# L3's graph attention: one edge pass with a running maximum per sixteen tiles, in place of a maximum pass and a sum pass

## What was changed

L3Max, L3Shift and L3Sum, shown above, go, and one class L3Edges takes their place. A table row gets six more words ahead of its features: a1 as twelve bf16 parts, three per head, which add up to it. L3Edges gathers each tile once and keeps its rows in a ring of 48. The field of target by edge is now a product with bf16 masks: a transposed one-hot less one, made from the stored list of each edge's target for eight tiles in one VectorE operation, times BIG on the diagonal (the away product), and, for each head, a matrix that sums the head's three parts over all targets times the tile's parts, transposed four tiles at a time on TensorE. The reduction runs per tile as before. After sixteen tiles the running maxima (in am, beside a2) are updated, the sixteen tiles' terms are picked with float32 transposed one-hots, and the weights are formed against the maximum so far. The sums of the group's first window are first multiplied by the exponential of the drop from the old maximum to the new one. ScalarE weights each tile's rows, head by head. Everything is one software pipeline over i, in which the sum product of tile k comes at i = k + 36.

In the diff the removed lines of the three old classes are left out, since they stand above in full; lines without a sign stay.

```diff
...
+    def __init__(self, K, table, al, less=None, out=None):
+        self.K, self.table, self.less = K, table, less
         self.n_g = EP // self.G
         self.row = [al(self.G * 64, BF16) for _ in range(2)]
+        self.ohT = out or [al(self.G * 64, BF16) for _ in range(2)]
...
     def vector(self, v, g):
         v.wait_ge(*self.row_in.n(g))
+        if self.less:
+            ins = v.tensor_scalar(self.ohT[g % 2], self.row[g % 2], self.K.lane[:, 0:1], self.less, ALU.is_equal, ALU.subtract)
+        else:
+            ins = v.tensor_scalar(self.ohT[g % 2], self.row[g % 2], self.K.lane[:, 0:1], None, ALU.is_equal)
+        ins.then_inc(*self.made.up)
...
+PW = 6
+CW = PW + AW
...
+        self.sel = W(256, BF16)
+        self.sel1 = W(4)
+        self.identB, self.bigI = W(64, BF16), W(64, BF16)
+        self.wi8, self.wiA = W(EP, I32), W(EP, I32)
...
         for t in range(T):
+            s.wait_ge(*self.parted.n(t // 5 + 1))
+            s.dma_start(K.tabC[t * PT:(t + 1) * PT, :], self.ftv[0:PT, t, 0:CW]).then_inc(*self.tabs.up(t))
...
         v.tensor_copy(self.identB, K.ident)
+        v.tensor_scalar(self.bigI, K.ident, BIG, None, ALU.mult)
         v.memset(self.acc[0:PT, :], 0.0)
+        v.tensor_tensor(self.sel1, K.ident[:, 0:4], K.ident[:, 4:8], ALU.add).then_inc(*own.up)
+        v.wait_ge(*own.all)
+        v.tensor_tensor(self.sel1, self.sel1, K.ident[:, 8:12], ALU.add).then_inc(*own.up)
+        v.wait_ge(*own.all)
+        v.tensor_copy(self.sel.rearrange("p (h e) -> p h e", h=4), self.sel1.unsqueeze(2).broadcast_to([128, 4, 128]))
         self.stats.vector(v)
+        for t in range(T + 4):
+            if t < T:
+                self.normalize(v, t)
+            if t >= 8 and t % 5 == 3:
+                self.part(v, t // 5 - 1)
+
+    def part(self, v, b):
+        own, ts = self.K.own_v, slice(5 * b, 5 * b + 5)
+        a1 = self.ftv[0:PT, ts, PW + D:PW + AW]
+        parts = self.ft.bitcast(BF16).rearrange("p (t c) -> p t c", c=2 * (PW + WA))[0:PT, ts, 0:12]
+        left = self.left.rearrange("p (t h) -> p t h", h=4)[0:PT, ts, :]
+        v.wait_ge(*self.stored.n(5 * b + 5))
+        v.tensor_copy(parts[:, :, 0:4], a1).then_inc(*own.up)
+        v.wait_ge(*own.all)
+        v.tensor_tensor(left, a1, parts[:, :, 0:4], ALU.subtract).then_inc(*own.up)
+        v.wait_ge(*own.all)
+        v.tensor_copy(parts[:, :, 4:8], left).then_inc(*own.up)
+        v.wait_ge(*own.all)
+        v.tensor_tensor(parts[:, :, 8:12], left, parts[:, :, 4:8], ALU.subtract).then_inc(*self.parted.up)
...
+                a.activation(self.ftv[0:PT, t, PW:PW + WA], p, ACT.Copy).then_inc(*self.stored.up)
...
+class L3Edges:
+
+
+    G, RG, RS, RO, SB, FB, TB = 16, 48, 32, 8, 3, 3, 4
+    FIELDS = (3, 4, 6)
 
     def __init__(self, K, proj):
         self.K, self.pr = K, proj
+        W, g, G = K.W, K.g, self.G
         K.w_at, K.g_at = proj.w_end, 0
+        self.n_g, self.n_b = EP // G, (NTE + self.TB - 1) // self.TB
+        self.rows = W(self.RG * CW)
+        self.away = Flipped(K, K.rowsD, W, less=1.0)
+        self.turn = Flipped(K, K.rowsD, W, out=[proj.ft[:, i * 1024:(i + 1) * 1024] for i in range(2)])
...
+    def slot(self, k):
+        return self.rows[:, k % self.RG * CW:(k % self.RG + 1) * CW]
+
+    def terms(self, q, n):
+        at = q * self.G % self.RG
+        return self.rows[:, at * CW:(at + n) * CW].rearrange("p (c w) -> p c w", w=CW)[:, :, PW + D:CW]
+
...
     def gpsimd(self, g):
         K = self.K
         for k in range(NTE):
+            if k >= self.RS and k % self.G == 0:
+                g.wait_ge(*self.copied.n(k // self.G - 1))
             if k >= self.RG:
+                g.wait_ge(*self.summed.n(k - self.RG + 1))
+            g.indirect_dma_start(out=self.slot(k), out_offset=None, in_=K.tabC, in_offset=row_index(K.idxD, k)).then_inc(*self.got.up(k))
 
     def vector(self, v):
+        K, pr, own, G = self.K, self.pr, self.K.own_v, self.G
...
+        for i in range(NTE + 39):
+            r, q, e = i % G, i // G - 1, i // G - 2
+            if i % 8 == 5 and i // 8 < self.away.n_g:
+                g8 = i // 8
+                if g8 >= 2:
+                    v.wait_ge(*self.field.n(8 * (g8 - 1)))
+                self.away.vector(v, g8)
+            k = i - 9
+            if 0 <= k < NTE:
+                c = k % G
                 v.wait_ge(*self.field.n(k + 1))
+                if k >= 2 * G:
+                    v.wait_ge(*self.kept.n(k - 2 * G + 1))
+                v.tensor_reduce(self.tm[k // G % 2][0:PT, 4 * c:4 * c + 4], self.field_bank(k)[0:PT, :].rearrange("p (h e) -> p h e", h=4),
+                                AXX, ALU.max).then_inc(*self.top.up)
+            k = i - 32
+            if 0 <= k < NTE:
+                if k >= self.RO:
+                    v.wait_ge(*self.summed.n(k - self.RO + 1))
+                v.tensor_scalar(self.oh[k % self.RO][:, 0:PT], K.iota[:, 0:PT], K.locD[:, k:k + 1], None, ALU.is_equal).then_inc(*self.oneh.up)
+            if 0 <= e < self.n_g and r == 0:
+                a1 = self.a1[e % 2].rearrange("p (c h) -> p c h", h=4)
+                v.wait_ge(*self.taken.n(e + 1))
+                v.tensor_tensor(two[:, :, 0:4], near[:, :, 0:4], a1, ALU.add)
+                v.tensor_tensor(two[:, :, 4:8], near[:, :, 0:4], near[:, :, 4:8], ALU.add).then_inc(*own.up)
                 v.wait_ge(*own.all)
+                v.scalar_tensor_tensor(out=self.two, in0=self.two, scalar=0.2, in1=self.two, op0=ALU.mult, op1=ALU.max).then_inc(*own.up)
+                if e:
+                    v.wait_ge(*self.expo.n(e))
                 v.wait_ge(*own.all)
+                v.tensor_tensor(rel, two[:, :, 0:4], two[:, :, 4:8], ALU.subtract).then_inc(*own.up)
                 v.wait_ge(*own.all)
+                v.tensor_scalar(self.rel, self.rel, 0.0, None, ALU.min).then_inc(*self.scored.up)
+            if 0 <= q < self.n_g:
+                self.group_vector(v, q, r, at8)
+            k = i - 38
+            if 0 <= k < NTE:
+                at = atA.at(k)
+                rows = pr.acc[0:PT, bass.ds(at, AW)]
+                if k % G == 0:
+                    g = k // G
+                    scale = self.scale[g % 2][0:PT, :]
+                    wide, sums = pr.acc[0:PT, bass.ds(at, D)].rearrange("p (h c) -> p h c", h=4), pr.acc[0:PT, bass.ds(at + D, 4)]
+                    v.wait_ge(*self.scaled.n(g + 1))
+                    if k:
+                        v.wait_ge(*self.added.n(k))
+                    v.tensor_tensor(wide, wide, scale.unsqueeze(2).broadcast_to([PT, 4, 64]), ALU.mult).then_inc(*own.up)
+                    v.tensor_tensor(sums, sums, scale, ALU.mult).then_inc(*own.up)
+                    v.wait_ge(*own.all)
                 v.wait_ge(*self.summed.n(k + 1))
                 if k:
                     v.wait_ge(*self.added.n(k))
+                v.tensor_tensor(rows, rows, K.bank[k % self.SB][0:PT, 0:AW], ALU.add).then_inc(*self.added.up)
         v.wait_ge(*self.added.all)
 
+    def group_vector(self, v, q, r, at8):
+        K, pr, own, G = self.K, self.pr, self.K.own_v, self.G
+        n, c0 = self.tiles(q), q * self.G
+        if r in (5, 8):
+            if q:
+                v.wait_ge(*self.picked.n(q))
+            self.turn.vector(v, 2 * q + (r == 8))
+        if r == 9:
+            if q:
+                v.wait_ge(*self.picked.n(q))
+                v.wait_ge(*self.kept.n(c0))
+            self.first = at8.at(c0)
+            v.tensor_tensor(self.was[0:PT, 0:4], pr.am[0:PT, bass.ds(self.first, 4)], pr.am[0:PT, bass.ds(self.first + 4, 4)], ALU.add).then_inc(*own.up)
+            v.wait_ge(*self.top.n(c0 + n))
+            v.wait_ge(*own.all)
+        if 9 <= r < 13:
+            for j in range(4 * (r - 9), min(4 * (r - 8), n)):
+                k = c0 + j
+                best = pr.am[0:PT, bass.ds((at8.at(k) if j else self.first) + 4, 4)]
+                if k:
+                    v.wait_ge(*self.kept.n(k))
+                v.tensor_tensor(best, best, self.tm[q % 2][0:PT, 4 * j:4 * j + 4], ALU.max).then_inc(*self.kept.up)
+        if r == 13:
+            v.wait_ge(*self.kept.n(c0 + n))
+            v.tensor_tensor(self.was[0:PT, 4:8], pr.am[0:PT, bass.ds(self.first, 4)], pr.am[0:PT, bass.ds(self.first + 4, 4)], ALU.add).then_inc(*own.up)
+            v.wait_ge(*own.all)
+            v.scalar_tensor_tensor(out=self.bent[0:PT, :], in0=self.was[0:PT, :], scalar=0.2, in1=self.was[0:PT, :], op0=ALU.mult, op1=ALU.max).then_inc(*own.up)
+            if q >= 2:
+                v.wait_ge(*self.scaled.n(q - 1))
+            v.wait_ge(*own.all)
+            v.tensor_tensor(self.drop[q % 2][0:PT, :], self.bent[0:PT, 0:4], self.bent[0:PT, 4:8], ALU.subtract).then_inc(*self.dropped.up)
+
     def scalar(self, a):
+        K, G = self.K, self.G
+        a.wait_ge(*self.empty.n(1))
+        for i in range(NTE + 36):
+            r, q, e = i % G, i // G - 1, i // G - 2
+            u = i // self.TB - 1
```

(217 more changed lines are left out.)

103 lines of the change are left out of this document (6 added, 97 removed).

## The computation

```python
x = x + _L3_gnn_ref(_layernorm(x, axis=-1), src, dst, L3_gnn_W, L3_gnn_attn_l, L3_gnn_attn_r)

def _L3_gnn_ref(feat, src, dst, W, attn_l, attn_r):
    n = feat.shape[0]
    ft = (feat @ W.T).reshape(n, HEADS, OUT_DIM)
    a1 = jnp.einsum('nhd,hd->nh', ft, attn_l)
    a2 = jnp.einsum('nhd,hd->nh', ft, attn_r)
    e = jax.nn.leaky_relu(a1[src] + a2[dst], negative_slope=ALPHA)
    m = jax.ops.segment_max(e, dst, num_segments=n)
    ex = jnp.exp(e - m[dst])
    s = jax.ops.segment_sum(ex, dst, num_segments=n)
    a = ex / s[dst]
    msg = ft[src] * a[:, :, None]
    out = jax.ops.segment_sum(msg, dst, num_segments=n)
    out = out.reshape(n, HEADS * OUT_DIM)
    return jax.nn.elu(out)
```

## The kernel as it stood

| | us |
|---|---|
| time before, median of 3 | 6712.4 (6706.54 to 6731.84) |
| the profiled execution's own time | 6741.77 |
| its span in the profile | 6739.9 |
| first gather of L3Max to the last addition of L3Sum, from the trace | 1052 |

### Its profile

One profiled execution on the slowest core, in us unless ns is written; L12 is line 12 of the kernel. 1 busy time (PEld: TensorE's weight loads), 2 busy tenths in 40 slices (PEclk: granted clock), 3 DMA queues, 4 the chain that ended last, 5 costly groups with the idle time before them and its releaser, 6 DMA issues. The chain is left out here.

```text
span 6739.9 us, 92074 instructions
## 1 busy us (share of the span) xinstructions
PE 4687.8 (70%) x21663; PEld 3033.1 (45%) x21663; DVE 3859.5 (57%) x14878; ACT 2184.1 (32%) x7553; POOL 3478.1 (52%) x3744
## 2 busy tenths in 40 slices
PE   3566675747895555638767774787779488788858
PEld 3223333636782222424445553555468233336635
DVE  8676543130005666352468887777641577778875
ACT  0000000212232222301344444444323288874421
POOL 3636665446636666456456663666212366656610
PEclk9786656868995767855689997999879699999978
DMA  1133335546745666113145555777446155564410
GB/s 47 49 94 91 91 92 161 182 138 215 233 157 153 180 179 180 17 45 93 55 140 163 150 148 143 235 235 238 139 149 183 56 172 175 171 154 139 139 42 20
DMA packets 526132, 916.94 MB, mean 136 GB/s; under 512 B 100305, under 2 KB 382880, under 8 KB 517168
## 3 DMA queue, kind: packets, MB, share of 16 engines
q0 software_dynamic: 170800, 477.35, 25.5%
q1 hardware_dynamic: 294378, 305.07, 14.4%
q10 hardware_dynamic: 60438, 128.64, 5.9%
HBM read 739.33 MB, written 171.37 MB: 135 GB/s over the span
## 5 line engine op out<-in xcount | busy, mean ns | idle before, releaser
L999 PE MATMUL bank<-small 128*125 128x256 f32 x1660 | 767.8, 590 | 467.6 <-DVE small L966 235.4
L947 POOL DMA_INDIRECT small<-tabA,idxD x830 | 807.5, 973 | 441.6 <-issue 189.2
L999 PEld LDWEIGHTS bank<-small 128*125 128x125 f32 x1660 | 368.1, 269 | 866.3 <-issue 451.1
L978 DVE TENSOR_TENSOR big<-big,bank 125x256 f32 x830 | 347.2, 418 | 491.7 <-PE bank L999 300.8
L2543 POOL DMA_INDIRECT small<-tabC,idxD x415 | 393.4, 948 | 331.2 <-issue 126.6
L2585 ACT ACTIVATE small<-cst,small 128x128 f32<-128x128 f32 x1660 | 531.9, 388 | 93.4 <-issue 42.6
L2596 PE MATMUL bank<-small 128*125 128x512 f32 x830 | 474.9, 656 | 124.9 <-issue 98.0
L2314 POOL DMA_INDIRECT big<-tabB,idxD x415 | 393.7, 949 | 302.2 <-PE bank L2377 151.9
L2128 POOL DMA_INDIRECT small<-tabT,idxS x415 | 395.1, 952 | 284.4 <-PE bank L2026 145.4
L1346 DVE COPY small<-bank 128x256 f32<-128x256 f32 x176 | 74.7, 425 | 798.5 <-PE bank L1401 394.5
L781 POOL DMA_INDIRECT recs<-pkS,rowS x391 | 382.0, 977 | 259.9 <-issue 101.0
(11 more groups left out here) (466 smaller groups left out, 11423.2 us busy)
## 6 DMA issues: line engine op xcount, KB each, us to landing
small<-eaS SPq DMA_DIRECT2D x830, 128.0 KB
big<-in_L_w ACTq DMA_DIRECT2D x56, 1024.0 KB
eaS<-small SPq DMA_DIRECT2D x415, 128.0 KB
big<-in_L2f_w ACTq DMA_DIRECT2D x64, 512.0 KB
ytab<-small ACTq DMA_DIRECT2D x176, 128.0 KB
big<-rowsS SPq DMA_DIRECT2D x52, 256.0 KB
small<-rowsD SPq DMA_DIRECT2D x52, 256.0 KB
small<-tabA,idxD POOLq DMA_INDIRECT x830
```

The source lines that it names most:

```text
L947: g.indirect_dma_start(out=self.gb[k % self.RG], out_offset=None, in_=K.tabA, in_offset=row_index(K.idxD, k)).then_inc(*self.got.up(k))
L978: v.tensor_tensor(rows, rows, K.bank[k % 4][0:PT, 0:D], ALU.add).then_inc(*self.added.up)
L999: p.matmul(self.K.bank[k % 4][0:PT, 0:D], self.oh[k % self.RO][:, 0:PT], self.gb[k % self.RG], start=True, stop=True).then_inc(*self.summe ...
```

## Expected

The prediction took VectorE to bound L3's fused edge stretch: 797 us of work, 35 us of filling and 78 us of waiting made 910 us, 142 us less. It expected 6570 us in all, 6480 to 6660 eight times in ten.

## Measured

Change in run time: +1.4%.

| | before | after |
|---|---|---|
| median of the interleaved runs, us | 6718.81 (6706.54 to 6731.84) | 6807.4 (6804.45 to 6824.25) |
| span of the profiled execution, us | 6739.9 | 6802.2 |
| first gather to last addition of L3's edges, us | 1052 | 1133 |

The ratio is 1.0137 (95% interval 1.0121 to 1.0152): slower by 1.4%, 89 us, where 142 us less were forecast. The stretch itself is 81 us longer (outside it the two profiled executions differ by 19 us the other way, so that their spans differ by 62 only). Here it is in the profile after, as the earlier trace rows has it before; the second line begins at the first addition.

The account below looks back on a forecast made before the run.

Parts of the forecast that it names:

- 797 us of its work: VectorE's work in L3's edge stretch: 1.55 us of priced operations plus an estimated 0.37 us a tile, 1.92 us times 415.
- 35 us of filling: Filling and draining the fused L3 edge pipeline of some 38 tiles, estimated to add 35 us.
- 3 us of waiting in each of 26 groups: At each group's sixteen float32 picks, VectorE, leading by about one tile, waits an estimated 3 us; 78 us together.
- The projection's loss of 4 us: In the projection, ahead of L3's edges, the bf16 parts added to table rows cost about 4 us.
- the sum made it 33.7: Per group of sixteen tiles in L3's edges: VectorE's 1.92 us a tile plus 3 us of waiting.
- The rival in the prediction: TensorE paces L3's edge loop without overlap: 2.7 us a tile, 1120 us, about 6820 us in all; slower at 0.06.

## Afterwards

### Why the prediction was wrong

The prediction held that fusing the two passes makes VectorE the engine that sets the end, and counted 797 us of its work, 35 us of filling and 3 us of waiting in each of 26 groups: 910 us for the stretch, 142 us less than before.

- **What was right.** The removed work went, and what VectorE keeps costs per operation about what the prediction took from before. Its durations add up to some 770 us (644 us for the four operations of every tile, 68 us for the masks, about 60 us for the group's small operations), near the 797 us forecast. But neighbours overlap, so it is busy for only 673.15 us: as time that VectorE needs, the term was some 124 us too high, which hid a part of the waiting that was left out. The projection's loss of 4 us is not visible beside the rest.
- **The step that failed: 3 us of waiting a group.** From the first addition on, a group of sixteen tiles takes 41.43 us; the sum made it 33.7 (16 times 1.92 and 3). VectorE is busy in 25.9 us of it (542.88 us in 21 full groups), so it waits about 15.5 us, where 3 were forecast. From the first addition to the last the stretch took 1036 us, where the sum had 875 for all groups: 161 of the 223 us by which the whole stretch missed the forecast of 910.
- **The main cause.** Once per group the maxima pass from VectorE to TensorE (the picks, which hand each edge its target's terms) and by way of ScalarE back to VectorE, and right in front of the picks TensorE fetches sixteen offsets into registers. It stands there for 2.7 us a group (70.1 us in all), and TensorE's granted clock is then 0.50, 1.2 GHz, for the picks, fields and sums behind: 3.5 us for eight picks that take 1.90 us at full clock. With that fetch alone moved four tiles earlier, while VectorE updates the maxima, the same work took 34.57 us a group, and the kernel was 1.3% faster than before (0.9868, 0.9838 to 0.9899) instead of 1.4% slower. The difference, 2.7%, is about 180 us of the 231 us between the 142 less that were forecast and the 89 more that were measured. That 34.57 us is only 2.6% above the forecast of 33.7 is in part luck: VectorE is busy for 25.6 us of it and waits for 9, where the sum had 30.7 of work and 3 of waiting.
- **Idle time and clock apart.** With the fetch moved away and a wait of nearly the same length put in its place (62.5 us over all groups), the picks were slow again, and the kernel stood at 1.0120 times before (1.0092 to 1.0148), within 13 us of the changed kernel on the same chip. From 0.9868 to 1.0120 is 2.5%, some 170 us, for 62.5 us of idle time. The other 107 us stand in TensorE's busy time: the same products took 807.4 us where they took 700.8 with the fetch moved and no wait in its place, at a mean clock of 0.70 instead of 0.78. The Trainium skill, "TensorE: Matmul & The Clock Gate", section "Why this matters for your kernels", warns of idle gaps between bursts of matmuls; the changed kernel's trace, 3.10 us of idle time ahead of the picks of one group and a clock of 0.50 for 13 us behind it, agrees.
- **Why the prediction did not see it.** Its 3 us are an estimate with no row behind it, its only prices of TensorE are from rows at a clock of 0.93, and it has no term for the register fetch, whose instructions no group by line shows. The trace of before hints at it: the waits of TensorE's weight loads in the sum pass hold one line of 27 idle times with no releaser, ahead of the product that uses such offsets. They are 30.0 us in all there; what they cost that kernel was not measured.

```profile
PEld bank L2737 <- issue: 30.0, 27, 1.4
```

- **The picks.** The prediction named them as the reason for the 3 us, and they are a cost: with fourteen of sixteen left out and the fetch where it was the kernel took 0.9864 of the time before, and with the fetch moved as well 0.9767. The two gains, 180 us and about 180 us, do not add up (250 us together), because both are taken from the same chain.
- **The rival in the prediction**, that TensorE paces every tile at 2.7 us without overlap, gave nearly the measured time (6820 us) by luck (its own prices, the head products at their highest, add up to 2.9 us): TensorE is busy for 770 of the 1036 us, 1.9 us a tile, and the tiles of a group that wait for no hand-off and no group work go by at 1.1 to 1.2 us.
- **Filling** was under-sized: 97 us pass from the first gather to the first addition, where the whole of filling and draining was put at 35. This is the other 62 us of the miss. No run took it apart; the trace shows GpSimd starting a gather about every 1.25 us, so that the gathers of 38 tiles take some 48 us (an estimate), more than the 35 by themselves:

```profile
5368.52 0.96 POOL L2605 DMA_INDIRECT big<-tabC,idxD  x1 [91.81 <-SPq L202]
5369.78 0.95 POOL L2605 DMA_INDIRECT big<-tabC,idxD  x1 [0.30 <-issue]
```

- **What stays open.** Of the 34.6 us a group with the fetch moved, VectorE is still busy in only some 25.6. VectorE's own fetch of offsets for the maxima stands in it with 61.0 us in 26 gaps; moving it to the group's start shortened its tile from 5.00 to 2.52 us and lengthened the group's first tile, and the kernel's ratio (0.9853, 0.9826 to 0.9880) is not told apart from the one without that move. VectorE has a second fetch, for the additions' offsets, right ahead of the rescaling of the sums; VectorE is idle there for another 49.9 us in 26 gaps that no engine releases, and no run moved it. In the changed kernel the two gaps are 60.0 and 45.3 us, 4.0 us a group: by themselves more than the 3 us of waiting that were forecast.

### What to carry to other kernels

When passes are fused into one software pipeline, sum not only each engine's work but the chain that goes through several engines once per group: whatever stands in it unseen, here a register fetch for dynamic offsets, is paid by all engines that wait behind. Fetch such offsets at a place where their engine waits anyway; "issue" idle time (idle time with no releaser in the profile) in front of a line that uses dynamic offsets shows where they may stand. And see whether TensorE's work behind a pause runs at half clock: the pause of 2.4 us a group before the picks (62.5 us in all) cost some 170 us here, more than twice its length.

### What the runs showed of the hardware

The Trainium skill, "Runtime: NRT & Kernel Launch", section "Instruction fetch mechanics", gives about 200 ns for a register load from the chip's main memory, which is another source; the price measured here is near it. Sixteen dependent VectorE updates of 125x4 elements last 166 ns each, but start 0.31 us apart in the trace, where four of them take 1.07 to 1.11 us.
